# Attention layer over an adjacency mask: the turn from one query block to the next, with the row maximum ahead of the next masking and two accumulator banks

## The edit

VectorE: with the block's last pair, the maximum of that pair is kept at once, and `row_max` follows it directly; both stand ahead of the next block's first mask. `column_max` comes after that first mask, no longer after the second. `take` comes 4 steps later in the program, and reads the block before the one that the next `av` fills.
TensorE: the transposes come one pair later, after `av` and ahead of `gen`; the last block's come two `av` later still, as no `gen` is left there. The accumulator alternates between banks 6 and 7, and the transposed and the spread maximum use the bank of their own block, which must have been taken (bank 0 for the last block).

```diff
+        def acc_bank(b, n):
+            return bank(6 + b % 2, n)
+        def max_bank(b):
+            return bank(0 if b == BLOCKS_A - 1 else 6 + b % 2, WA)
...
             def row_max_t(b):
                 pe.wait_ge(part_ready, b + 1)
+                if 2 <= b < BLOCKS_A - 1:
+                    pe.wait_ge(num_taken, b - 1)
...
             def av(n):
                 b, t = n // PAIRS, n % PAIRS
                 pe.wait_ge(exp_done, n + 1)
-                if t == 0 and b > 0:
-                    pe.wait_ge(num_taken, b)
+                if t == 0 and b > 1:
+                    pe.wait_ge(num_taken, b - 1)
...
-            def column_max(n):
-
-                if n >= PAIRS and n % PAIRS == 1:
+            def at_turn(n):
+                late = 4 if n >= STEPS else 2
+                return PAIRS <= n < STEPS + PAIRS and n % PAIRS == late
+
+            for n in range(AHEAD):
+                if at_turn(n):
                     row_max_t(n // PAIRS - 1)
-                if n >= PAIRS and n % PAIRS == 2:
+                gen(n)
+                if at_turn(n):
                     row_max_b(n // PAIRS - 1)
-
-            for n in range(AHEAD):
-                gen(n)
-                column_max(n)
...
             for m in range(STEPS):
+                n = m + AHEAD
+                if n >= STEPS and at_turn(n):
+                    row_max_t(n // PAIRS - 1)
                 av(m)
-                if m + AHEAD < STEPS:
-                    gen(m + AHEAD)
-                if m + AHEAD < STEPS + PAIRS:
-                    column_max(m + AHEAD)
+                if n < STEPS and at_turn(n):
+                    row_max_t(n // PAIRS - 1)
+                if n < STEPS:
+                    gen(n)
+                if at_turn(n):
+                    row_max_b(n // PAIRS - 1)
...
             for n in range(STEPS):
-                if n >= RING_S and (n - RING_S) % PAIRS == PAIRS - 1:
-                    take((n - RING_S) // PAIRS)
+                b, t = n // PAIRS, n % PAIRS
                 mask_scores(n)
-                if n >= PAIRS and n % PAIRS == 1:
-                    column_max(n // PAIRS - 1)
-                if n >= 1:
+                if t == 0:
+                    if b >= 1:
+                        column_max(b - 1)
+                else:
                     keep_max(n - 1)
-                if n >= 1 and n % PAIRS == 0:
-                    row_max(n // PAIRS - 1)
-            keep_max(STEPS - 1)
-            row_max(BLOCKS_A - 1)
+                if t == PAIRS - 1:
+                    keep_max(n)
+                    row_max(b)
+                if t == AHEAD - PAIRS + 1 and b >= 2:
+                    take(b - 2)
```

More of the change, by code:

```diff
@@ L411, in row_max_t @@
                 pe.wait_ge(part_ready, b + 1)
+                if 2 <= b < BLOCKS_A - 1:
+                    pe.wait_ge(num_taken, b - 1)
                 for c in range(SUB_A):
-                    mm = pe.transpose(bank(7, WA)[:, c * P:(c + 1) * P], part_max[:, c * P:(c + 1) * P],
+                    mm = pe.transpose(max_bank(b)[:, c * P:(c + 1) * P], part_max[:, c * P:(c + 1) * P],
                                       identF[:, :])
@@ L420, in row_max_b @@
                 for c in range(SUB_A):
-                    mm = pe.matmul(bank(7, WA)[:, c * P:(c + 1) * P], max_c[:, c:c + 1].to_broadcast([P, P]),
+                    mm = pe.matmul(max_bank(b)[:, c * P:(c + 1) * P], max_c[:, c:c + 1].to_broadcast([P, P]),
                                    identF[:, :], start=True, stop=True)
@@ L427, in av @@
                 pe.wait_ge(exp_done, n + 1)
-                if t == 0 and b > 0:
-                    pe.wait_ge(num_taken, b)
+                if t == 0 and b > 1:
+                    pe.wait_ge(num_taken, b - 1)
                 for q in range(2):
                     for c in range(SUB_A):
-                        mm = pe.matmul(bank(6, 512)[:, c * E:(c + 1) * E], pair(n)[:, q, c * P:(c + 1) * P],
+                        mm = pe.matmul(acc_bank(b, 512)[:, c * E:(c + 1) * E], pair(n)[:, q, c * P:(c + 1) * P],
                                        U0[:, 2 * t + q, :], start=(t == 0 and q == 0 and c == 0),
@@ L625, in copy_max @@
                     act.wait_ge(sub_done, (b - 1) * PAIRS)
-                act.activation(maxb[:, b % 2, :], bank(7, WA), ACT.Copy).then_inc(mb_copied, 1)
+                act.activation(maxb[:, b % 2, :], max_bank(b), ACT.Copy).then_inc(mb_copied, 1)
             def exps(n):
@@ L827, in column_max @@
                 dve.wait_ge(mT_ready, b + 1)
-                dve.tensor_reduce(max_c[:, :], bank(7, WA).rearrange("p (c w) -> p c w", w=P), AX.X,
+                dve.tensor_reduce(max_c[:, :], max_bank(b).rearrange("p (c w) -> p c w", w=P), AX.X,
                                   ALU.max).then_inc(mc_ready, 1)
@@ L832, in sub @@
                 dve.wait_ge(mb_copied, BLOCKS_A)
-                dve.tensor_tensor(pair(n), pair(n), bank(7, WA).unsqueeze(1).to_broadcast([P, 2, WA]), ALU.subtract
+                dve.tensor_tensor(pair(n), pair(n), max_bank(BLOCKS_A - 1).unsqueeze(1).to_broadcast([P, 2, WA]), ALU.subtract
                                   ).then_inc(sub_dve, 1)
@@ L838, in take @@
                 dve.wait_ge(av_done, (b + 1) * PAIRS)
-                acc = bank(6, SUB_A * E).rearrange("p (c k) -> p c k", k=E)
+                acc = acc_bank(b, SUB_A * E).rearrange("p (c k) -> p c k", k=E)
                 dve.reciprocal(den_r[:, 0:SUB_A], acc[:, :, D]).then_inc(rden_ready, 1)
```

## The program it belongs to

```python
h = relu(layernorm(x))
anchor_adj = einsum('md,de,ne->mn', h, weight, input)      # 6144 x 6144
scores = where(adj > 0, anchor_adj, NEG_PAD)
atten = softmax(scores / 0.07, axis=1)
x = x + atten @ input
```

## The kernel as it stood

| what | value |
|---|---|
| time, median of 3 (lowest to highest) | 2789.3 us (2787.82 to 2790.72) |
| profiled execution, its time / its span | 2790.33 / 2788.5 us |
| TensorE busy | 2630.6 us (94%) |
| VectorE busy | 2164.3 us (78%) |
| mask, L810, 384 times | 953 ns each |
| running maximum, L819, 368 times | 959 ns each |
| scores, L404 to L406, 768 times each | 384, 342, 340 ns each, overlapping |
| weighted values, L432, 4608 times | 275 ns each, overlapping; 575.8 us busy |

### Profiler output for the unedited kernel

The page is one execution under the profiler, slowest core; times in us unless marked ns, Lnnn a source line. Parts: engine busy times, 40 slices in busy tenths (PEclk is TensorE's granted clock), DMA queues, the critical chain, the costliest instruction groups (busy, mean ns, idle before and its releaser), DMA issues.

```text
span 2788.5 us, 53359 instructions
## 1 busy us (share of the span) xinstructions
PE 2630.6 (94%) x21506; PEld 2578.5 (92%) x21506; DVE 2164.3 (78%) x3080; ACT 762.5 (27%) x987; POOL 667.2 (24%) x379
## 2 busy tenths in 40 slices
PE   4899999999999998999999988999999979999998
PEld 3799999999999997999999988999999969999998
DVE  5877777777777775888888877888888778887877
ACT  5555555666555556000000000111111010000000
POOL 0377666777776672000000000000000000000000
PEclk8999999999999999999999998999999989999999
DMA  6766665666666650222222221222222212222222
GB/s 252 253 202 197 198 200 191 189 211 192 203 196 203 201 171 2 69 69 69 69 69 69 69 69 53 69 69 69 69 75 70 79 36 77 78 69 70 85 69 80
DMA packets 69661, 329.74 MB, mean 118 GB/s; under 512 B 6320, under 2 KB 7216, under 8 KB 68784
## 3 DMA queue, kind: packets, MB, share of 16 engines
q1 hardware_dynamic: 69424, 326.26, 35.5%
HBM read 279.84 MB, written 46.40 MB: 117 GB/s over the span
## 4 chain that ended last, share of the span: by engine, by line
PE 91%; DVE 5%; issue 2%; ACT 1%; DMA 1%; DVEq 0%; SPq 0%; POOL 0%; ACTq 0%
PE ps L496 56%; PE ps L432 19%; PE ps L404 4%; PE ps L405 4%; PE ps L406 4%; DVE ps L819 1%; PE ps L363 1%; PE ps L366 1%; PE ps L353 1%; DVE part_max L823 1%; PE ps L421 1%; DVE stats L737 0%; ACT arena L602 0%; DVE arena L753 0%; PE ps L413 0%
## 5 line engine op out<-in xcount | busy, mean ns | idle before, releaser
L930 DVE SCALAR_TENSOR_TENSOR arena<-arena,T,key_hi 128x768 f32<-128x768 uint8 (+1 forms) x1152 | 1144.0, 1016 | 273.2 <-PE ps L496 268.2
L496 PEld LDWEIGHTS ps<-U,arena 128*128 128x128 f32 x9216 | 1037.3, 193 | 24.1 <-issue 14.2
L496 PE MATMUL ps<-U,arena 128*128 128x129 f32 x9216 | 1039.0, 276 | 21.1 <-DVE arena L930 21.1
L339 POOL TENSOR_TENSOR arena<-arena,maxb 128x768 f32<-128x768 f32 x372 | 666.4, 1851 | 391.7 <-ACT maxb L626 391.7
L432 PE MATMUL ps<-U,arena 128*128 128x129 f32 x4608 | 575.8, 275 | 5.6 <-DVE X L844 4.2
L432 PEld LDWEIGHTS ps<-U,arena 128*128 128x128 f32 x4608 | 563.6, 192 | 10.3 <-issue 8.6
L810 DVE SCALAR_TENSOR_TENSOR arena<-stage,ps 128x768 f32<-128x768 int32 x384 | 366.0, 953 | 227.8 <-PE ps L432 223.1
L496 PEld LDWEIGHTS ps<-stage,arena 128*128 128x128 f32 x4608 | 518.6, 192 | 13.9 <-issue 8.4
L496 PE MATMUL ps<-stage,arena 128*128 128x129 f32 x4608 | 519.8, 276 | 11.4 <-DVE arena L930 11.4
L819 DVE TENSOR_TENSOR ps<-ps,arena 128x768 f32<-128x768 f32 x368 | 352.8, 959 | 0.1
L618 ACT ACTIVATE stage<-stage 128x1536 uint8<-128x1536 int32 x192 | 283.8, 1479 | 209.8 <-DMA stage<-adj_dram 209.6
(11 more groups left out here) (96 smaller groups left out, 748.8 us busy)
## 6 DMA issues: line engine op xcount, KB each, us to landing
stage<-adj_dram SPq DMA_DIRECT2D x192, 768.0 KB, 5.1
key_hi<-mask_scr SPq DMA_DIRECT2D x96, 1152.0 KB, 5.6
mask_scr<-stage SPq DMA_DIRECT2D x64, 576.0 KB, 6.4
G<-g_scr SPq DMA_DIRECT2D x14, 384.0 KB, 6.9
X<-x_dram SPq DMA_DIRECT2D x4, 768.0 KB, 9.2
arena<-keys_dram SPq DMA_DIRECT2D x1, 3072.0 KB, 17.6
g_scr<-key_lo SPq DMA_DIRECT2D x8, 384.0 KB, 2.8
U<-values_dram SPq DMA_DIRECT2D x1, 3072.0 KB, 15.1
```

The costliest lines, as they stand in the source:

```text
L339: pool.tensor_tensor(pair(n), pair(n), maxb[:, b % 2, :].unsqueeze(1).to_broadcast([P, 2, WA]), ALU.subtract).then_inc(sub_done, 1)
L496: mm = pe.matmul(bank(2 * s + c // 3, 512)[:, (c % 3) * E:(c % 3 + 1) * E], pring[:, j % RING, c * P:(c + 1) * P], U_of[l][:, j, :], start ...
L930: dve.scalar_tensor_tensor(out=pring[:, j % RING, :].rearrange(two, h=2), in0=R[:, ds(q * WG, WG)].rearrange(two, h=2), scalar=T[:, j:j + ...
```

## Expected

The prediction took TensorE to bound the dense layer, idle only at block turns. Removing 40.4 us of waits plus about 2 us for restarts and the last block's end gave 2789.3 - 42 = 2747 us, range 2741 to 2757.

## Timing with the edit

New time over old: 0.9826, so faster.

The changed kernel takes 2741.2 us (median of 4 runs, 2738.9 to 2743.6) against 2790.0 us (4 runs, 2787.8 to 2791.0) of the kernel before, which ran beside it: a ratio of 0.9826 with the 95% interval [0.9809, 0.9843], or 48.8 us less. The profiled span is 2740.2 us against 2788.5 us, 48.3 us less.

The account below looks back on a forecast made before the run.

Parts of the forecast that it names:

- The step on VectorE's new chain: At a block's turn: row maximum ready about 4 us after the last mask begins, TensorE reaching the transposes near 4.8 us.
- The mask that the next scores wait for: At the turn, on VectorE: it ends near 5.0 us after the last mask begins, about when the transposes end.
- The case in which the kernel would have got slower: At each turn, VectorE's chain delays `gen` or exponentials beyond the old waits, for instance 3 us against 2.5: 2797 us; chance 0.02.
- A term too small: TensorE's restarts after the waits, plus the end of the last block: about 2 us saved in all.
- A term too large: TensorE's waits at turns for row maximum (30.8 us), column maximum (5.4 us) and accumulator (4.2 us): all 40.4 us removed.

## Review

### Why the prediction was right, and which terms of its sum were mis-sized

**The main cause.** The change made the kernel faster by 48.8 us (2790.0 to 2741.2 us; ratio 0.9826, interval [0.9809, 0.9843]) because TensorE, which bounds the dense layer, no longer stops at the turn from one query block to the next. It stopped three times a turn, for the row maximum (1.85 us), the column maximum (0.45 us) and the accumulator (0.20 us); a block took 61.86 us with these stops and takes 58.54 us without. The prediction was right in naming the turn as the place where TensorE idles and VectorE as what it waits for, and right that the kernel gets faster. It forecast 2747 us, with 2741 to 2757 us as its range; 2741.2 us is only just inside, and two of the four runs (2738.9 and 2740.4 us) lie below it. The sum came this near partly by luck, as two of its terms were mis-sized in opposite directions (below).

**The step on VectorE's new chain held.** It was argued that the reduction would be ready about 4 us after the block's last mask begins, and that TensorE would come to the transposes after about 4.8 us. In the changed kernel's trace it is 401.54 - 397.65 = 3.9 us and 402.26 - 397.65 = 4.6 us. The mask that the next scores wait for was expected to end near 5.0 us; it ended after 4.75 us, 0.1 us before the scores began, so there is little to spare. The case in which the kernel would have got slower, longer waits for masks or exponentials at each turn, did not happen: TensorE waited 1.7 us in all for masks, as before, and for exponentials only in the first and the last block. At the turn looked at, the first exponential was ready 1.3 us before its weighted sum.

**Which edit earns what.** VectorE's order alone saved 31.2 us (2757.7 us), the later transposes alone 31.8 us (2757.2 us), both together 42.5 us (2746.4 us), and the two accumulator banks alone 7.4 us (2781.6 us). The two reorders work on the same two waits: either one removes the wait for the column maximum and all but 0.51 of the 1.85 us for the row maximum, and the second removes that rest. The banks work on another wait, and add nearly in full: 42.5 + 7.4 = 49.9 us against 48.8 us measured for all.

**A term too small: what a stop costs beside its wait.** The sum had about 2 us for all restarts and the end of the last block, a figure for which it gave no row. Six kernels with zero to three stops a turn give about 0.25 us for each stop, 0.8 us for the three stops, and with some 14 turns about 11 us. This is why a turn became 3.3 us cheaper while its waits were 2.5 us. For the accumulator the traces show what the piece is: mostly overlap that the stop takes away. Without a stop, the weighted sum of a block starts 0.17 us after a scores matmul that itself lasts 0.34 us. With both reorders but one accumulator bank, where only the stop for the accumulator is left, it starts 0.55 us after it, while the view counts 0.22 us of idle time: 0.16 us of lost overlap is not in the view. The next scores then come 1.34 us after the weighted sum's start in place of 1.26 us, 0.08 us more. The Trainium skill, page "TensorE: Matmul & The Clock Gate", section "Single matmul latency", gives a single bf16 matmul at the full clock a fixed part of about 166 ns beside its columns, and its section "Step-by-step: what each phase is for" says that matmuls in a direct row hide it. By that figure three stops cost an estimated 0.5 us a turn. The runs here agree in kind, but measured 0.8 us, for matmuls on fp32 data; the measurement decides.

**A term too large: the waits of the first and the last turn.** All 40.4 us of the three waits were counted as removed. In the first block TensorE has no weighted sums to do yet and still waits 1.6 us for the row maximum (2.3 us before). In the last block the wait moved: the 2.6 us for the row maximum went, but TensorE now idles 3.3 us before the block's first weighted sum, where it idled 1.3 us before, since the maximum, GpSimd's subtraction and the exponential follow each other with nothing left to do beside them. Waits of TensorE in the dense layer came down from 30.8 + 5.4 + 4.2 + 1.7 + 1.3 = 43.4 us to 1.6 + 4.7 + 1.7 = 8.0 us, that is by 35.4 us and not by 40.4 us.

**What the terms make together.** 35.4 us of waits, about 11 us for the stops, and the 1.7 us that the kernel before lost at a lower clock (last section) are 48 us. The changed kernel lost an estimated 1.4 us of this again, at a lower clock behind its 3.3 us stop in the last block: from ScalarE's copy of the maximum at the fifteenth turn to the end of the last weighted sum it took 96.8 us (931.38 to 1028.19 us), the kernel before 96.7 us (979.07 to 1075.74 us), though by its waits and stops there (one of 3.3 us, against three of 0.2, 2.6 and 1.3 us, with 0.25 us for each stop) it should have been about 1.3 us shorter. So the last turn won nothing. That leaves about 47 us, against 47.6 us by which the last weighted sum of the dense layer ended earlier (1075.74 against 1028.19 us) and 48.3 us between the two spans.

### What to carry to other kernels

On the engine that bounds a stage, count the stops and not only the idle time: here each cost about 0.25 us beside what the trace shows as a wait, so a 0.2 us wait was worth 0.45 us. Compare the starts of neighbouring instructions with and without the stop: idle time counted from the end of an instruction leaves out the overlap that was lost. A wait between two engines can be shortened from either side, by bringing the producer's work forward or by putting the consumer's later; here the two did not add up (31 and 32 us alone, 42.5 us together), so price the second by what the first leaves. At the first and last round of a pipeline check what else the engine could do: the wait removed in the last round here stood again before the next instruction, and the last turn won nothing.

### What the runs showed of the hardware that had not been expected

In the kernel before, in two of the thirteen blocks from the second turn to the last but one, TensorE ran at the lower of its two clock levels for a while after the stop of 1.85 us; after stops of the same length at the other turns it did not. The timeline of TensorE in one of them:

```profile
288.47 1.50 PE L432 MATMUL ps<-U,arena 128*128 128x129 f32 x12
...
292.89 0.55 PE L413 MATMUL ps<-identF,part_max 128*128 128x128 f32 x3 [1.85 <-DVE part_max L823]
293.27 2.43 PE L432 MATMUL ps<-U,arena 128*128 128x129 f32 x12
295.35 0.67 PE L404 MATMUL ps<-G,key_hi 128*128 128x384 f32 x1
```

Busy time in the kernel before over the same stretch (the third figure from the right is the granted clock):

```profile
290.00:293.00 3.00, 1.15 (x7) 0.83 (x7) 2.79 (x3) 0.19 (x1) 0.00 (x0) 1.00 0.81 231
293.00:297.50 4.50, 4.50 (x23) 4.40 (x24) 1.76 (x3) 0.00 (x0) 0.00 (x0) 0.62 0.32 131
297.50:300.00 2.50, 2.50 (x22) 2.50 (x22) 1.00 (x2) 0.49 (x1) 1.25 (x1) 1.00 0.78 280
```

The same twelve matmuls took 2.43 us in place of 1.50 us, and the granted clock was 0.62 on average over 4.5 us, a mix of 1.2 and 2.4 GHz (0.50, that is 1.2 GHz, from 294 to 297 us), then full again. It cost less than the slower matmuls suggest, since the wait for the column maximum, 0.45 us, vanished behind them: these two blocks took 62.74 and 62.66 us against 61.86 us, about 0.9 and 0.8 us more, 1.7 us in this execution. The same thirteen blocks of the changed kernel all took 58.54 us. The kernel with the two banks alone kept the 1.85 us stops and shows no such block among these thirteen (61.3 to 61.4 us each), so the stop alone does not decide it. How often it happens in executions without a profile stays open.

At the last turn, where TensorE stops for longer, it came in five of the six kernels. Behind the 3.3 us stop of the changed kernel TensorE stood at the lower level for most of 3.5 us:

```profile
993.00:996.50 3.50, 3.50 (x18) 3.50 (x19) 3.50 (x5) 3.11 (x5) 3.50 (x3) 0.55 0.00 0
997.00:999.00 2.00, 2.00 (x20) 2.00 (x19) 2.00 (x4) 1.70 (x3) 2.00 (x2) 1.00 0.00 0
```

The two other kernels with a 3.3 us stop there (the later transposes alone, and both reorders with one bank) fell as well. Of the three with a stop of 2.65 us there, the two banks alone and VectorE's order alone fell, and the kernel before did not.
